# A macaron block with attention on 8 cores: who issues the scratch stores and maxima, single PSUM banks in rings of three, constant rows by ACT, a new order

### What is the reference?

```python
# x: (16, 512, 128) f32; 16 heads of 8
x = x + 0.5 * ffn(layernorm(x))
x = x + attention(layernorm(x))          # causal
x = x + 0.5 * ffn(layernorm(x))

def ffn(x):          # blockwise MXFP4 fake quantisation, blocks of 32
    return einsum('bsd,od->bso', quant(x, delta_act), quant(weight, delta_w)) + bias

def quant(x, delta):
    amax  = max(abs(block of 32))
    scale = exp2(floor(log2(amax)) - 2) * exp2(0.5 * tanh(4 * delta))
    xs    = block / scale
    return scale * sign(xs) * fp4_round(clip(abs(xs), 0, 6))

def attention(x):    # q, k, v by Wq, Wk, Wv
    logits = where(causal_mask, -max_float, q @ k.T * 8 ** -0.5)
    e = exp(logits - max(logits))
    return (e / sum(e)) @ v @ Wo.T
```

### What does the change do?

- ACT instead of SyncE issues the scratch stores and the writes of the maxima.
- "top" units become single banks, three in a ring (before: two units of two banks), and the exponentials get three banks (before two).
- DMA fills the constant rows of tiles 1 to 3 only; ACT writes those of tiles 4 to 7 by copies (64 rows, so that a load then overwrites eight of them). A fill is waited for by group, and the loads of a tile written by ACT wait for that copy.
- The values hold 9 columns a head instead of 32, so they are not zeroed on ACT; VectorE clears the "pv" bank once.
- Normalising moves between ACT, VectorE and GpSimd; GpSimd gets such a step.
- The 13 weight steps on VectorE stay 13, re-ordered so that the tanh factor is needed later.
- The scheduler's constants change: the attention order, the last chunks, their banks (the last two use the "top" banks), urgencies, and a model of DMA landing times.

```diff
-TOP_UNITS, EXP_BANKS, GROUPS_KEPT, OUTPUTS_KEPT = 2, 2, 4, 2
-BANKS_EACH = 2
+TOP_UNITS, EXP_BANKS, GROUPS_KEPT, OUTPUTS_KEPT = 3, 3, 4, 2
+BANKS_EACH = 1
...
-URGENT = [60.0, 40.0, 20.0, 10.0, 0.0]
-URGENT_WEIGHTS = 45.0
-URGENT_LAST = [0.0, 0.0, 0.0, 0.0, 0.0]
-ENGINES_AT = dict(DVE=3.3, Pool=3.9, PE=3.6, ACT=3.9, SP=13.0)
+URGENT = [81.8, 82.2, 640.7, 63.3, -6.3]
+URGENT_WEIGHTS = 532.5
+URGENT_LAST = [-312.3, 27.1, 54.1, 150.4, -300.0]
+ENGINES_AT = dict(DVE=3.3, Pool=3.9, PE=3.6, ACT=3.9, SP=6.9)
 
 FIRST_CHUNKS = [(0, 1), (1, 1), (2, 2), (4, 2), (6, 2)]
 FIRST_BANKS = ["misc", "exp0", "exp1", "misc", "misc"]
-FIRST_ON_ACT, LAST_ON_ACT = (2, 3, 4), (0, 1, 2)
-ATTENTION = [0, 1, 2, 3, 5, 6, 7, 4]
-LAST_CHUNKS = [(0, 2), (2, 2), (5, 1), (6, 2), (4, 1)]
-SOONER = {}
+FIRST_NORMED_BY = ["DVE", "DVE", "Pool", "Pool", "Pool"]
...
+LAST_NORMED_BY = ["Pool", "Pool", "Pool", "DVE", "DVE"]
+ATTENTION = [0, 1, 2, 4, 3, 6, 5, 7]
+LAST_CHUNKS = [(0, 2), (2, 2), (5, 2), (7, 1), (4, 1)]
+LAST_BANKS = ["misc", "misc", "misc", "top0", "top1"]
+SOONER = {"o_recip": 6.4, "save": -13.7, "maxT": 50.7, "exp": 24.1, "o_copy": 7.3, "b_v_copy": 11.9,
+           "back": 52.0, "scores": 10.8, "pv": -7.4, "max_rows": -2.9, "b_v": 4.2, "top": -34.0, "mask": 17.0, "products": 13.4, "o_norm": -18.4, "maxT_copy": 10.5}
+
+FILLS = [(1, 1), (2, 2)]
+SET_BY_ACT = [4, 5, 6, 7]
+SET_AT = 5.0
...
+        for g, (i0, n) in enumerate(FILLS):
+            self.step("fill", g, "SP", 1.8, [], least=6.9)
+        fill_of = {i: g for g, (i0, n) in enumerate(FILLS) for i in range(i0, i0 + n)}
+        for i in SET_BY_ACT:
+            for which in range(2):
+                self.step("set_rows", (i, which), "ACT", 1.05, [], least=SET_AT)
+                self.also("load", (i, 0), ("set_rows", (i, which)))
...
-            steps = self.normalised(LAST, c not in LAST_ON_ACT)
-            self.chain(steps, c, n, "misc", [("o_norm", i) for i in range(i0, i0 + n)])
+            steps = self.normalised(LAST, LAST_NORMED_BY[c])
+            ready = [("o_norm", i) for i in range(i0, i0 + n)]
+            if LAST_BANKS[c] != "misc":
+                ready += tops[-TOP_UNITS:]
+            self.chain(steps, c, n, LAST_BANKS[c], ready)
...
-        values = sb("values", [P, TILES, H, CT])
+        values = sb("values", [P, TILES, H, DH + 1])
...
-            sp.wait_ge(fills_set, 2)
-            for tiles, filled in ((slice(1, 2), early_filled), (slice(2, TILES), late_filled)):
-                k = tiles.stop - tiles.start
-                for stack in (q_stack, k_stack):
-                    sp.dma_start(stack[ROWS:P, tiles].rearrange("r i h t -> r i (h t)"),
-                                 stack[ROWS:P, 0].rearrange("r h t -> r (h t)").unsqueeze(1)
-                                 .to_broadcast([P - ROWS, k, H * P])).then_inc(filled, 16)
-
             for step, n in plan.steps_of("SP"):
-                if step == "save":
-                    tiles, _ = chunk(step, n)
-                    sp.wait_ge(*after("b_p3", n))
-                    sp.dma_start(scratch[tiles].rearrange("i s n r t -> r (i s n) t"),
-                                 qk_parts[:, tiles].rearrange("r i s n t -> r (i s n) t")).then_inc(saved[n], 16)
-                elif step == "load":
+                if step == "load":
 
                     i, part = n
                     sp.wait_ge(saved[plan.first_of[i]], 16)
+                    if i in SET_BY_ACT and part == 0:
+                        sp.wait_ge(*after("set_rows", (i, 1)))
+                    elif part == 0 and i == 0:
+                        sp.wait_ge(fills_set, 2)
...
-                elif step == "max_rows":
-                    sp.wait_ge(*after("maxT_copy", n))
-                    if n == 0:
-                        sp.wait_ge(early_filled, 2 * 16)
-                        sp.wait_ge(late_filled, 2 * 16)
-                    sp.dma_start(q_stack[ROWS:ROWS + PARTS, n], max_T[:, n, :]).then_inc(max_rows[n], 16)
+                elif step == "fill":
+
+                    tiles = slice(FILLS[n][0], sum(FILLS[n]))
+                    sp.wait_ge(fills_set, 2)
+                    for stack in (q_stack, k_stack):
+                        sp.dma_start(stack[ROWS:P, tiles].rearrange("r i h t -> r i (h t)"),
+                                     stack[ROWS:P, 0].rearrange("r h t -> r (h t)").unsqueeze(1)
+                                     .to_broadcast([P - ROWS, FILLS[n][1], H * P])).then_inc(filled[n], 16)
...
+                elif kind == "normed":
+                    tiles, _ = chunk(step, n)
+                    src, dst, mv, r = dict(a_normed=(x_in, normed, mean_var, rstd),
+                                           b_normed=(x1, z, b_mean_var, b_rstd),
+                                           t_normed=(x2, normed, mean_var, rstd))[step]
+                    pool.wait_ge(*after(step[:2] + "rstd", n))
+                    for i in range(tiles.start, tiles.stop):
+                        last = G.tensor_scalar(dst[:, i, :], src[:, i, :], mv[:, i, 0:1], r[:, i:i + 1], ALU.subtract, ALU.mult)
+                    last.then_inc(done(step, n), 1)
                 elif step == "values_one":
                     tiles, _ = chunk(step, n)
-                    pool.wait_ge(*after("values_zero", n))
...
-                elif step == "values_zero":
-                    tiles, k = chunk(step, n)
+                elif step == "set_rows":
+
+                    i, which = n
                     act.wait_ge(consts_set, 11)
-                    flat = values[:, tiles].rearrange("p i h c -> p (i h c)").rearrange("p (r t) -> p r t", t=P)
-                    nc.scalar.activation(flat, causal[:, 0:1, P - 1:P].to_broadcast([P, 4 * k, P]), ACT.Copy, scale=0.0)\
-                        .then_inc(done(step, n), 1)
+                    rows = slice(P // 2, P)
+                    stack = (q_stack, k_stack)[which][rows, i].rearrange("r h t -> r (h t)").bitcast(f32)\
+                        .rearrange("r (m t) -> r m t", t=P // 2)
+                    if which:
+                        nc.scalar.activation(stack, ones_bf[rows].bitcast(f32).unsqueeze(1).to_broadcast([P // 2, H, P // 2]),
+                                             ACT.Copy).then_inc(done(step, n), 1)
+                    else:
+                        nc.scalar.activation(stack, causal[rows, 0:1, P // 2:P].to_broadcast([P // 2, H, P // 2]), ACT.Copy,
+                                             scale=0.0).then_inc(done(step, n), 1)
...
+                elif step == "save":
+                    tiles, _ = chunk(step, n)
+                    act.wait_ge(*after("b_p3", n))
+                    nc.scalar.dma_start(scratch[tiles].rearrange("i s n r t -> r (i s n) t"),
+                                        qk_parts[:, tiles].rearrange("r i s n t -> r (i s n) t")).then_inc(saved[n], 16)
+                elif step == "max_rows":
+
+                    act.wait_ge(*after("maxT_copy", n))
+                    if n == 0:
+                        for g in range(len(FILLS)):
+                            act.wait_ge(filled[g], 2 * 16)
+                    nc.scalar.dma_start(q_stack[ROWS:ROWS + PARTS, n], max_T[:, n, :]).then_inc(max_rows[n], 16)
...
-                lambda: V.reciprocal(w_unit[:], w_pow2[:]),
-                lambda: V.tensor_tensor(w_inv[:], w_unit[:], inv_factor[:, 0:NB], ALU.mult),
-                lambda: V.tensor_tensor(t0, w, per_w_block(w_inv[:]), ALU.mult),
+                lambda: V.reciprocal(w_inv[:], w_pow2[:]),
+                lambda: V.tensor_tensor(t1, w, per_w_block(w_inv[:]), ALU.mult),
+                lambda: V.tensor_scalar(w_half[:], w_pow2[:], 0.5, None, ALU.mult),
+                lambda: V.tensor_tensor(t0, t1, per_w_block(inv_factor[:, 0:NB]), ALU.mult),
                 lambda: V.tensor_scalar(w_tmp[1][:].bitcast(i32), w_tmp[0][:].bitcast(i32), EXPONENT_BELOW_TWO, None,
                                         ALU.bitwise_and),
+                lambda: V.scalar_tensor_tensor(w_scale[:], w_half[:], act_factor, factor[:, 0:NB], ALU.mult, ALU.mult),
                 lambda: V.tensor_scalar(w_tmp[2][:], w_tmp[1][:], FP4_LOW, ROUNDER, ALU.max, ALU.mult),
                 lambda: V.scalar_tensor_tensor(w_tmp[1][:], w_tmp[0][:], FP4_TOP, w_tmp[2][:], ALU.min, ALU.add),
                 lambda: V.tensor_tensor(t3, t1, t2, ALU.subtract),
-                lambda: V.tensor_tensor(w_scale[:], w_pow2[:], factor[:, 0:NB], ALU.mult),
-                lambda: V.scalar_tensor_tensor(t0, t3, -FP4_TOP, per_w_block(w_scale[:]), ALU.max, ALU.mult),
-                lambda: V.tensor_scalar(w_tmp[1][:], w_tmp[0][:], act_factor, 0.5, ALU.mult, ALU.mult),
+                lambda: V.scalar_tensor_tensor(t1, t3, -FP4_TOP, per_w_block(w_scale[:]), ALU.max, ALU.mult),
...
+            V.memset(PV_BANK[:], 0.0).then_inc(pv_cleared, 1)
...
-                        if i == 0:
-                            pe.wait_ge(fills_set, 2)
-                        else:
```

(74 more changed lines are left out.)

6 lines of the change are left out of this document (3 added, 3 removed).

### What did one profiled run look like?

The page is one execution under the profiler, slowest core; times in us unless marked ns, Lnnn a source line. Parts: engine busy times, 40 slices in busy tenths (PEclk is TensorE's granted clock), DMA queues, the critical chain, the costliest instruction groups (busy, mean ns, idle before and its releaser), DMA issues.

```text
span 152.9 us, 4396 instructions; the slowest of 8 cores (149.2 to 152.9 us)
## 1 busy us (share of the span) xinstructions
PE 107.9 (71%) x1379; PEld 75.7 (50%) x1379; DVE 99.6 (65%) x269; ACT 78.7 (51%) x173; POOL 45.8 (30%) x119
## 2 busy tenths in 40 slices
PE   0021378488855937999999999999798787955232
PEld 0010246255544625665877777777576565733021
DVE  4799996800991852489985967896835770226870
ACT  3773327444315525538555767676778968620010
POOL 7662222400207201511313132353434212602200
PEclk9999999758999997799999999999999999995555
DMA  2588888645464663226400000000000000110001
GB/s 39 144 195 173 171 173 169 129 134 174 107 193 117 174 155 94 76 43 185 119 2 10 3 0 8 4 0 4 5 8 2 4 2 4 34 39 0 17 0 51
DMA packets 12278, 11.33 MB, mean 74 GB/s; under 512 B 7504, under 2 KB 10320, under 8 KB 12256
## 3 DMA queue, kind: packets, MB, share of 16 engines
q1 hardware_dynamic: 11968, 11.05, 29.3%
q10 hardware_dynamic: 288, 0.00, 0.1%
HBM read 5.64 MB, written 2.10 MB: 51 GB/s over the span
## 4 chain that ended last, share of the span: by engine, by line
PE 51%; issue 12%; DVE 9%; DMA 8%; ACT 7%; SPq 7%; POOL 2%; POOLq 1%; ACTq 0%; DVEq 0%
PE exp L835 16%; PE pv L835 12%; PE top L835 12%; PE misc L835 6%; SPq L471 4%; DMA q_stack<-max_T 3%; ACT probs L634 3%; PE misc L975 3%; DMA qk_scratch<-qk_parts 3%; DMA delta<-L_ffn_delta_w 2%; SPq L466 2%; ACT qk_parts L565 1%; PE misc L983 1%; POOL b_rstd L528 1%; ACT zT L565 1%
## 5 line engine op out<-in xcount | busy, mean ns | idle before, releaser
L812 DVE TENSOR_REDUCE neg_max<-top 128x2 f32<-128x768 f32 (+3 forms) x44 | 47.6, 1122 | 21.4 <-PE top L835 21.2
L634 ACT ACTIVATE probs<-exp 128x512 f32<-128x512 f32 (+1 forms) x88 | 45.2, 557 | 23.1 <-PE exp L835 22.6
L835 PE MATMUL exp<-q_stack,k_stack 128*128 128x128 bf16 x320 | 29.3, 223 | 9.5 <-DMA q_stack<-max_T 6.3
L543 POOL TENSOR_SCALAR_AFFINE_SELECT probs<-probs 128x512 f32<-128x512 f32 x32 | 20.1, 636 | 48.7 <-ACT probs L634 48.6
L835 PEld LDWEIGHTS exp<-q_stack,k_stack 128*128 128x128 bf16 x320 | 19.7, 98 | 19.0 <-issue 16.8
L835 PE MATMUL top<-k_stack,q_stack 128*128 128x512 bf16 (+3 forms) x128 | 27.4, 302 | 1.0 <-DMA k_stack<-qk_scratch 0.7
L835 PE MATMUL pv<-probs,values 128*32 128x128 f32 x640 | 23.1, 278 | 1.1 <-POOL probs L543 0.7
L835 PE MATMUL top<-causal,ident_bf 128*128 128x128 bf16 (+2 forms) x88 | 21.6, 246 | 0.0
L835 PEld LDWEIGHTS pv<-probs,values 128*32 128x32 f32 x640 | 16.2, 111 | 4.8 <-issue 3.1
L835 PEld LDWEIGHTS top<-k_stack,q_stack 128*128 128x128 bf16 x128 | 11.4, 98 | 8.2 <-issue 3.2
L835 PEld LDWEIGHTS top<-causal,ident_bf 128*128 128x128 bf16 x88 | 8.7, 98 | 0.4
(11 more groups left out here) (125 smaller groups left out, 159.6 us busy)
## 6 DMA issues: line engine op xcount, KB each, us to landing
q_stack<-qk_scratch SPq DMA_DIRECT2D x8, 288.0 KB
k_stack<-qk_scratch SPq DMA_DIRECT2D x24, 96.0 KB
q_stack<-q_stack SPq DMA_DIRECT2D x1, 1344.0 KB
k_stack<-k_stack SPq DMA_DIRECT2D x1, 1344.0 KB
qk_scratch<-qk_parts SPq DMA_DIRECT2D x3, 384.0 KB, 3.9
x_in<-L_attn_x SPq DMA_DIRECT2D x3, 128.0 KB, 2.9
qk_scratch<-qk_parts SPq DMA_DIRECT2D x2, 192.0 KB, 4.6
out<-x_in SPq DMA_DIRECT2D x3, 128.0 KB, 1.8
```

Of the source, the lines that this page charges most:

```text
L543: G.affine_select(out=own, in_=own, compare_op=ALU.is_ge, fill=0.0, base=0, pattern=[[0, HG], [1, P]], channel_multiplier=-1).then_inc(don ...
L634: nc.scalar.activation(probs[:, group % GROUPS_KEPT, start:start + width], EXP[scores.index(n) % len(EXP)][:, 0:width], ACT.Exp, scale=SCALE)\
L812: V.tensor_reduce(neg_max[:, i, heads[0]:heads[0] + BANKS_EACH * len(heads)], by_bank[:, :, 0:len(heads) * width].rearrange("p b (h k) -> ...
L835: return nc.tensor.matmul(out, lhsT, rhs, start=start, stop=True, skip_group_check=True)
```

### How long did it take before?

| | |
|---|---|
| time, median of 3 runs | 154.36 us (154.28 to 155.68) |
| profiled execution, its own time | 154.44 us |
| its span on the slowest core (3) | 152.9 us |
| spans of the 8 cores | 149.2 to 152.9 us |
| busy: PE, DVE, ACT, POOL | 107.9 (71%), 99.6 (65%), 78.7 (51%), 45.8 (30%) us |
| mean granted TensorE clock, core 3 | 0.918 |
| moved by DMA | 11.33 MB, mean 74 GB/s |
| of which the fills, by their issues | 2 x 224 KB and 2 x 1344 KB |
| one reduction of two full banks (128x1024) to maxima | 1.215 us (median) |

### What was predicted before the run?

TensorE was taken to set the pace in attention, with SyncE's queue on the chain of waits ahead and a tail behind: 154.4 - 5.5 - 4.5 + 1.0 = 145.4 us, range 139.5 to 151.5 us.

### Faster or slower?

Change in run time: -3.8%.

The kernel takes 150.0 us (median of 4 runs, 148.17 to 152.19) against 154.32 us before (154.14 to 155.68). The ratio is 0.962, with a 95% interval of 0.951 to 0.973; it leaves two disturbed runs of the four out, and so stands for about 148.4 us (0.962 x 154.32). The change made the kernel faster by 3.8%, between 2.7% and 4.9%.

The account below looks back on a forecast made before the run.

Parts of the forecast that it names:

- queue and fills: Ahead of attention, 30 to 60 us: maxima off SyncE's queue and fewer DMA fills give back 5.5 us of TensorE's idle time.
- the tail: Behind attention: a bank of its own for the last large tile saves 4.1 us, order about 0.4 us; 4.5 us together.
- once attention runs: During attention: TensorE sets the pace, being busy 19.88 of the 20 us from 60.
- the costs: Added maxima on VectorE, mostly beneath TensorE, and ACT's issues and copies, mostly absorbed by a third bank: 1 us charged.
- main term: In the tail: the wait from 133.80 to 137.90 for a shared bank, last tile's products done, goes: 4.1 us.
- More reductions: 88 maxima instead of 44 add some 6.5 us on VectorE, mostly beneath TensorE; 0.15 us of each estimated fixed.
- The way to the other side: ACT's issues and copies delay stores and exponentials, TensorE's clock is lowered: 156.5 us; slower by over 1% given 0.05.

### Why was the prediction right, and where its terms were wrong?

The forecast was 145.4 us, in 139.5 to 151.5, faster at 0.90. The kernel took 150.0 us against 154.32: faster and within the range, by 4.3 us on the medians (5.9 by the ratio of 0.962) where 9 were forecast. Of the forecast's large terms, queue and fills were worth less than said and mostly in another place, the tail's was mis-sized, and what rings and order bring had no term, so the total is partly luck.

**The main cause** is two halves of the change that work together. Three single banks each for maxima and exponentials, in an order made for them, let TensorE run on where the exponentials set the pace; maxima issued by ACT and a smaller fill keep that order fed. With rings and new order, but queue and fills as before, the kernel kept a ratio of 0.986, a gain of 1.4%; with queue and fills too it is 0.962. From the first exponential to the last group of products attention took 84.1 us before, 77.7 with rings and order, and 74.1 with both (means of the cores). The late lead is the rings' and the order's: from 100 to 120 us TensorE took 290 products in 17.5 us before, 368 in 19.5 after, and 383 in 19.8 with queue and fills put back. Both third banks are needed in that order. With two banks for the exponentials the kernel took 162.7 us, 14.9 us more by the ratios, and TensorE waited 11.0 us for ACT in 21 waits; with two for the maxima 160.7 us, 12.8 us more, and it waited 5.8 us for VectorE. The order is needed too: with the scheduler's old constants (and VectorE and ACT normalising as before), and all else of the change, the kernel took 162.7 us, as VectorE was full with maxima (19.35 of the 20 us from 60) while ACT made 8 exponentials there instead of 22. The rings put alone into the kernel before, with the same old constants, took 155.07 us, a ratio of 1.005: no gain, but no such loss either.

The step that failed is that TensorE, "once attention runs", sets the pace throughout, read from 19.88 of 20 us busy in 60 to 80. By it the rings could bring nothing and stood only among the costs, 1 us in all. In 100 to 120 TensorE was busy 17.86 of 20 us for 293 products on the slowest core, and is now busy 19.52 for 378 on the same core. The row stood in the same view.

**Queue and fills** were forecast to give back 5.5 of the 9.2 us that TensorE stood idle in 30 to 60. The mechanism was right and the size nearer than the place. Putting both back in the new order cost 2.4 points of ratio, 3.7 us (0.024 x 154.3). With SyncE issuing again the landing of a store, 4.47 us, and six loads stood ahead of the maxima, from 59.88 to 69.27 us. But that wait lies in 60 to 80: there TensorE took 208 products with both put back, against 281. In 30 to 60 its idle time fell by only 1.1 us from the kernel before (6.9 to 5.8, means of the cores). The smaller fill does act there: with DMA filling seven tiles again TensorE had taken 203 products by 60 us instead of 229, and the first exponential came 2.5 us later. What the same queue and fills are worth with the old rings and order was not measured.

That gain at the front is hidden by a loss. By 60 us the kernel before had taken 238 products (mean), the kernel after 229, and the first exponential comes 4.9 us later than before, at 53.7 instead of 48.8. The maxima are not what is late: on the means the first reduction starts at 37.2 instead of 39.0, and the first tile's maxima are split at 43.2 instead of 42.8. But TensorE transposes them 0.4 us after that in the kernel before, and 4.4 us after it in the kernel after, whose order puts the next tile's scores first and waits for their load (2.28 us on core 0). The kernel before on core 3, then the kernel after on core 0:

```profile
41.48 0.22 POOL L558 TENSOR_TENSOR max_parts<-max_res,max_parts 128x16 bf16<-128x16 f32 x1
41.84 0.22 PE L937 MATMUL misc<-ident_bf,max_parts 128*48 128x128 bf16 x1 [0.57 <-POOL max_parts L558]
```

```profile
43.78 0.22 POOL L588 TENSOR_TENSOR max_parts<-max_res,max_parts 128x16 bf16<-128x16 f32 x1
45.38 0.38 PE L885 MATMUL top<-k_stack,q_stack 128*128 128x256 bf16 x2 [2.28 <-DMA k_stack<-qk_scratch]
...
48.18 0.30 PE L985 MATMUL misc<-ident_bf,max_parts 128*48 128x128 bf16 x1
```

The kernel before with the rings alone transposes 3.0 us late and has its first exponential at 53.6 us. So neither the new queue nor GpSimd, which normalises in the kernel after and not there, is needed for the late front. GpSimd does normalise slowly, and the first store goes 2.4 us later (27.7 instead of 25.4), but the first load goes 0.6 us earlier all the same. An order that transposes at once wasn't tried.

The Trainium skill, DMA: Bandwidth & Descriptors, section "Issuing engines are not separate DMA queues", has it that issuing from several engines saves only the sequencer's time, usually small beside the DMA. The Trainium skill, DMA: Bandwidth & Descriptors, section "Anatomy of one DMA — SWDGE (gpsimd) path", adds that a DMA's semaphore wait is spent on the issuing sequencer. The trace agrees with the second: the load behind the 4.47 us of landing is held on SyncE, and other tiles' maxima behind it. So what moving the issues saved here was not small, 2.1 points or 3.3 us with the queue alone put back.

**The tail** was forecast to give 4.5 us by a bank of its own for the last tile, and gave 0.3 (18.0 to 17.7). Its main term, 4.1 us, was mis-sized. It ran from the large tiles' turning back at 133.80 to the last tile's at 137.90, as if the last tile's products had been done by then. They were not: on that core they end at 134.74 and ACT has copied them at 135.52.

```profile
134.31 0.43 PE L835 MATMUL pv<-probs,values 128*32 128x128 f32 x8
134.92 0.60 ACT L565 ACTIVATE o_T<-pv 128x512 f32<-128x512 f32 x1 [1.64 <-PE pv L835]
...
137.90 1.07 PE L975 MATMUL misc<-ident,o_T 128*128 128x128 f32 x4 [0.79 <-DVE x L828]
```

So the wait that a bank could save was 2.4 us (that core and the mean), and it fell to 1.0. Of the 1.4 us won, 1.0 is lost behind it: from the end of that turning back to the end of the kernel it takes 14.8 us instead of 13.8. There a wait for VectorE took its place. The timeline of the kernel after:

```profile
132.30 1.58 POOL L558 TENSOR_SCALAR normed<-x,mean_var,rstd 128x128 f32<-128x128 f32 x2 [0.18 <-POOL rstd L550]
...
133.61 0.46 PE L885 MATMUL top<-wT,zT 128*128 128x128 f32 x2
133.99 0.42 DVE L802 TENSOR_REDUCE amax<-normed 128x8 f32<-128x256 f32 x1 [1.14 <-POOL normed L558]
...
136.31 0.28 DVE L878 TENSOR_TENSOR x<-top,x 128x128 f32<-128x128 f32 x1
```

The last tile's projection ends at 134.07 and is taken up at 136.31, behind another chunk's steps on VectorE, which had stood idle for 1.14 us until GpSimd's normalising ended. Giving that normalising to VectorE, the order made anew, made the tail 19.3 us, not shorter. That VectorE's work sets the tail fits both, and isn't shown by itself.

**More reductions** were put at 6.5 us of VectorE, mostly hidden. The durations grew by 6.4 us in all (88 x 0.634 against 44 x 1.122), as forecast (a reduction of one full bank takes 0.680 us and one of two 1.215, medians, so some 0.145 us is fixed, where 0.15 was estimated); VectorE's busy time for them grew by 3.8 us (51.4 against 47.6), as the records of neighbouring reductions overlap. VectorE's idle time just ahead of them fell from 21.4 to 13.8 us, so they were hidden.

**The way to the other side**, that ACT's issues delay the exponentials, did not come: ACT idles 14.9 us before the exponentials, down from 23.1. The granted clock of 30 to 40 us, 0.72 before, is now 1.00 in that window on core 3, and 0.91 in 40 to 60; as the kernel after has no more products done by 60 us, no gain can be shown from it there.

### What carries over to other kernels?

Count the work done by the end of each stretch, not the busy time in it, and do it through to the last window: the gain is where the counts part. Rings and order are one change. The deeper rings paid only in an order that used them, and that order cost 12.8 us and more without one of their banks; so test a resource with the order held fixed. When an order is made anew, look at what it moved back: here the first tile's transposing stood ready for 4.4 us. In a queue that also waits for semaphores, look at what stands behind each wait. Before a wait is counted as a gain, take its length from when its own input is ready, and look at which engine is next in line behind it.

### What did the runs show that was not expected?

- One bank of 512 columns less costs more than the whole gain: 14.9 us (exponentials) and 12.8 us (maxima) by the ratios, at order kept. The waits that TensorE names from 60 to 140 us are shorter (11.0 and 5.8 us); where the rest sits isn't shown. The Trainium skill, PSUM — Partial Sum Buffer, section "Specifications (TRN2)", gives eight banks per partition; both kernels use all (maxima, exponentials, "pv" and the shared one: 4 + 2 + 1 + 1 before, 3 + 3 + 1 + 1 after), so the third exponential bank came out of the maxima's pairs.
- Values of 9 columns instead of 32 bring the weight load from 110 to 91 ns (medians) and leave the product at 273 ns.
- GpSimd takes about 0.8 us for a 128x128 normalising step (796 to 910 ns in the last chunks) where VectorE takes 0.34 to 0.35 us in the first chunks.
- Rings and the scheduler's old constants took 155.07 us in the kernel before and 162.73 us in the kernel after: with queue, fills, values and landing model changed, the same constants give a ratio that is 5 points worse, and which of these does it is open.
